# The last three groups of a pipelined transformer layer get instruction sequences of their own

### What is the reference?

```python
h = concat([cls_tok, tok(x)], axis=1)                      # (64, 38, 256)
h = h + attn(layernorm(h))
h = h + ffn(layernorm(h))

# attn: inner width 512, 4 heads of 128
x_mlstm, z = split(x @ W_up); x_act = silu(causal_conv4(x_mlstm) + conv_b)
q, k, v = headwise(x_act, Wq), headwise(x_act, Wk), headwise(x_mlstm, Wv)
ig, fg = gates(concat([q, k, v]))
logD = cumsum-differences(log_sigmoid(fg)) + ig, causal    # (38 x 38) a head
C = q k^T / sqrt(128) * exp(logD - rowmax(logD))
h = (C / (max(|C.sum|, exp(-rowmax)) + 1e-6)) @ v          # then normalised a head
out = ((hn * norm_w + skip * x_act) * silu(z)) @ W_down

# ffn: shared SwiGLU (256-512-256) plus one of 32 experts (same sizes) a row
e = argmax(x @ gate_w); xs = x * sigmoid(max(x @ gate_w))
out = swiglu(x, shared) + swiglu(xs, routed[e])
```

### Which lines change?

The general order now serves the first eight steps only. Steps 9 and 10 are written out on each engine. On TensorE the heads follow the decay and the products of older groups stand behind them; the second half of the shared down product and the feed-forward rows of the older group move behind pieces of the next step. Three instead of two head tiles of each of the last two groups are normalised on ScalarE. Banks for the transposed rows and ranks of the last two groups change, and in the last step VectorE has the score and the rank ahead of the first product of gate and up.

```diff
-            for n in range(G + 3):
+            for n in range(G):
                 step(group(n), group(n - 1), group(n - 2), group(n - 3))
+        near, next_last, last = (Group(n, n % 2) for n in range(G - 3, G))
         def rank_bank(m):
-            return ab[0] if m.n == G - 1 else mb[1]
+            return {G - 2: fb[0], G - 1: ab[0]}.get(m.n, mb[1])
+        def xn2_banks(m):
+            return fb if m.n >= G - 2 else mb
+        def by_act(n):
+            return NT * NH // 2 * n + NH * max(0, n - (G - 2))
+        def by_dve(n):
+            return NT // 2 * n - max(0, n - (G - 2))
...
@@ GpSimd @@
             pipeline(pool, step)
+            step(None, last, next_last, near)
+            step(None, None, last, next_last)
+            rstd2_of(last)
+            sort.base_put(pool, next_last.n)
+            xs_put(last)
+            number(last)
...
@@ ScalarE, step 10 @@
+            a, m = last, next_last
+            q_of(a)
...
+            exp_m_d(a)
+            tanh_score(m)
+            skip_of(a)
+            silu_g_of(m, 0)
+            head_norm(a, 0)
+            silu_g_of(m, 1)
+            head_norm(a, 1)
+            silu_g_of(m, 2)
+            head_norm(a, 2)
+            silu_g_of(m, 3)
+            score_rows(m)
+            ffn_t_of(m, (0,))
+            att_t_of(a, (0,))
+            ffn_t_of(m, (1,))
...
@@ VectorE, step 9 @@
+            f, a, m = last, next_last, near
...
+            last_channel(a, 1)
+            expert_act(m, 1)
+            conv_of(f, 0, (1,))
+            last_channel(a, 2)
+            head_norm(a, 3)
+            last_channel(a, 3)
+            rank_of(m)
+            state(a)
+            past_of(m)
+            expert_act(m, 2)
+            conv_of(f, 0, (2, 3))
+            conv_of(f, 1, (1,))
+            expert_act(m, 3)
+            conv_of(f, 1, (2, 3))
+            h2_of(a)
+            mixed_gates(f)
...
@@ VectorE, last step @@
             def last_group(split):
-                m = Group(G - 1, (G - 1) % 2)
+                m = last
                 ln2_stats(m)
+                base_of(next_last)
                 xn2_of(m)
                 xn2_lo_of(m)
                 route(m)
                 choose(m)
-                expert_act(m, 0)
                 score_of(m)
                 rank_of(m)
+                expert_act(m, 0)
+                past_of(m)
...
@@ TensorE @@
+            f, a, m = last, next_last, near
+            q_of(a, range(1, NH))
+            h_rows_of(f)
+            scores(a, 0)
...
+            v_of(a, 2)
+            to_columns(mb, xn2, s_xn2, m.n, s_xn2t_mm)
+            f_sums(a)
+            v_of(a, 3)
+            gates_t(a)
+            up(f, 0)
+            tops_t(a)
+            decay(a, 0)
+            decay(a, 1)
+            decay(a, 2)
+            decay(a, 3)
+            route(m)
+            up(f, 1)
+            heads(a, 0)
+            heads(a, 1)
+            gate_up(m, 0)
+            heads(a, 2)
+            heads(a, 3)
+            up(f, 2)
+            up(f, 3)
+            gate_up(m, 1)
+            up(f, 4)
+            up(f, 5)
+            ranks(m)
+            mixed_gates(f)
+            up(f, 6)
+            heads_t(a)
+            up(f, 7)
+            gate_up(m, 2)
+            down(a)
+            gate_up(m, 3)
+            att_rows(a)
+            shared_down(m, (0,))
+
+            a, m = last, next_last
+            q_of(a, range(NH))
+            scores(a, 0)
...
+            v_of(a, 0)
+            shared_down(near, (1,))
+            v_of(a, 1)
+            to_columns(fb, xn2, s_xn2, m.n, s_xn2t_mm)
+            v_of(a, 2)
+            f_sums(a)
+            v_of(a, 3)
+            gates_t(a)
+            ffn_rows(near)
+            tops_t(a)
+            decay(a, 0)
...
+            decay(a, 3)
+            route(m)
+            heads(a, 0)
+            heads(a, 1)
+            heads(a, 2)
+            heads(a, 3)
+            gate_up(m, 0)
+            gate_up(m, 1)
+            ranks(m)
+            gate_up(m, 2)
+            gate_up(m, 3)
+            heads_t(a)
+            shared_down(m, (0,))
+            down(a)
+            att_rows(a)
+            shared_down(m, (1,))
+            ffn_rows(m)
```

More of the change, by code:

```diff
@@ L300, in group @@
                 return Group(g, g % 2) if 0 <= g < G else None
-            for n in range(G + 3):
+            for n in range(G):
                 step(group(n), group(n - 1), group(n - 2), group(n - 3))
+        near, next_last, last = (Group(n, n % 2) for n in range(G - 3, G))
         def rank_bank(m):
-            return ab[0] if m.n == G - 1 else mb[1]
-        def final(e, f, a):
-            return not (e or f or a)
+            return {G - 2: fb[0], G - 1: ab[0]}.get(m.n, mb[1])
[5 more added lines that the diff above has]
+            return NT // 2 * n - max(0, n - (G - 2))
         @block.sync
@@ L333, in clear_zones, with xs_out, base_out @@
                 sp.dma_start(dram.listed.rearrange("(p k) o -> p (k o)", p=SLOT), unlisted).then_inc(s_zone, 16)
-            def step(e, f, a, m):
[L336 to L347, removed]
+            def xs_out(m):
+                sp.wait_ge(s_xs, NT * m.n + NT)
+                dst = dram.xs[m.n * GT:(m.n + 1) * GT, :].rearrange("(j p) d -> p j d", p=R)
+                sp.dma_start(dst, xs_rows[:]).then_inc(s_xs_out, 16)
+            def base_out(m):
+                sp.wait_ge(s_base, 2 * m.n + 2)
+                dst = dram.base[m.n * GT:(m.n + 1) * GT, :].rearrange("(j p) d -> p j d", p=R)
+                sp.dma_start(dst, base_rows[:, :, 0:D]).then_inc(s_base_out, 16)
+            def step(e, f, a, m):
+                if m:
+                    xs_out(m)
+                    base_out(m)
+                if e.n < G - 1:
                     load_patches(Group(e.n + 1, 1 - e.p))
-                if e is not None and e.n == 1:
+                if e.n == 1:
                     clear_zones()
             pipeline(sp, step)
+            xs_out(near)
+            base_out(near)
+            xs_out(next_last)
             def last_rows(which):
@@ L357, in last_rows @@
                     sort.first_loads(sp, w_exp)
+                    base_out(next_last)
                 elif which == 1:
-                    sp.wait_ge(s_xs, NT * G)
-                    dst = dram.xs[(G - 1) * GT:, :].rearrange("(j p) d -> p j d", p=R)
-                    sp.dma_start(dst, xs_rows[:]).then_inc(s_xs_out, 16)
-                else:
-                    sp.wait_ge(s_base, 2 * G)
-                    dst = dram.base[(G - 1) * GT:, :].rearrange("(j p) d -> p j d", p=R)
-                    sp.dma_start(dst, base_rows[:, :, 0:D]).then_inc(s_base_out, 16)
+                    xs_out(last)
+                else:
+                    base_out(last)
             sort.last_rows = last_rows
@@ L567, in head_norm, with att_t_of @@
                                    scale=rstd_h[:, j, h:h + 1]).then_inc(s_hn_act, 1)
-            def att_t_of(a):
-                for c in range(KD):
+            def att_t_of(a, halves=range(KD)):
+                for c in halves:
                     act.wait_ge(s_wd_mm, KD * a.n + c + 1)
@@ L577, in xn2_t_of @@
                     act.wait_ge(s_xn2t_mm, KD * m.n + c + 1)
-                    copy(xn2_hi[:, c, :], mb[c][:, 0:GT]).then_inc(s_xn2t, 1)
+                    copy(xn2_hi[:, c, :], xn2_banks(m)[c][:, 0:GT]).then_inc(s_xn2t, 1)
             def tanh_score(m):
@@ L595, in silu_g_of, with ffn_t_of @@
                 act.activation(silu_g[:, k % 2, :], mb[0][:, 0:GT], ACT.Silu).then_inc(s_sg, 1)
-            def ffn_t_of(m):
-                for c in range(KD):
+            def ffn_t_of(m, halves=range(KD)):
+                for c in halves:
                     act.wait_ge(s_sd_mm, KD * m.n + c + 1)
@@ L602, in step @@
             def step(e, f, a, m):
-                if final(e, f, a):
-                    return
                 if a: q_of(a)
@@ L652, in _ @@
             pipeline(act, step)
+            f, a, m = last, next_last, near
+            q_of(a)
+            h_rows_of(f)
+            c_t_of(a, 0)
+            c_t_of(a, 1)
+            c_t_of(a, 2)
+            c_t_of(a, 3)
+            v_of(a, 0)
+            log_f(a)
+            v_of(a, 1)
+            xn_t_of(f)
+            v_of(a, 2)
+            xn2_t_of(m)
+            v_of(a, 3)
+            decay(a, 0)
+            decay(a, 1)
+            xm_of(f, 0)
+            decay(a, 2)
+            decay(a, 3)
+            xm_of(f, 1)
+            exp_m_d(a)
+            tanh_score(m)
+            silu_g_of(m, 0)
+            skip_of(a)
+            xm_of(f, 2)
+            head_norm(a, 0)
+            xm_of(f, 3)
+            silu_g_of(m, 1)
+            head_norm(a, 1)
+            silu_z_of(f, 0)
+            silu_z_of(f, 1)
+            head_norm(a, 2)
+            silu_z_of(f, 2)
+            silu_z_of(f, 3)
+            silu_g_of(m, 2)
+            score_rows(m)
+            att_t_of(a)
+            silu_g_of(m, 3)
```

(157 more changed lines are left out.)

### What did one profiled run look like?

The page is one execution under the profiler, slowest core; times in us unless marked ns, Lnnn a source line. Parts: engine busy times, 40 slices in busy tenths (PEclk is TensorE's granted clock), DMA queues, the critical chain, the costliest instruction groups (busy, mean ns, idle before and its releaser), DMA issues.

```text
span 729.3 us, 11752 instructions
## 1 busy us (share of the span) xinstructions
PE 651.3 (89%) x4013; PEld 546.4 (75%) x4013; DVE 471.1 (65%) x1529; ACT 390.4 (54%) x856; POOL 229.1 (31%) x249
## 2 busy tenths in 40 slices
PE   5799889999999999999999878858899999999992
PEld 3777768878878878878878857736678888888782
DVE  0543776876876876876876854556576767777670
ACT  0338638529529529529529518304366666666550
POOL 3000110143143143143143133145326666422541
PEclk9699899999999999999999977977999999999997
DMA  8239110020020020020010010026599999989860
GB/s 300 78 104 362 50 50 1 19 84 18 18 84 19 18 84 19 18 84 18 19 35 19 18 33 16 18 58 241 161 409 383 383 373 380 369 294 388 296 237 15
DMA packets 46260, 101.69 MB, mean 139 GB/s; under 512 B 10951, under 2 KB 32245, under 8 KB 41328
## 3 DMA queue, kind: packets, MB, share of 16 engines
q1 hardware_dynamic: 35184, 89.07, 33.9%
q0 software_dynamic: 9488, 8.52, 4.5%
q10 hardware_dynamic: 1520, 3.23, 1.3%
HBM read 80.17 MB, written 23.32 MB: 142 GB/s over the span
## 4 chain that ended last, share of the span: by engine, by line
PE 69%; DVE 14%; ACT 6%; issue 4%; POOL 3%; DMA 3%; SPq 0%; DVEq 0%; POOLq 0%
PE bank L1154 14%; PE bank L1922 14%; PE bank L1941 8%; PE bank L1277 5%; PE bank L1122 5%; PE bank L1256 3%; DVE stats_h L859 3%; PE bank L1180 2%; PE bank L1218 2%; POOL rstd_h L421 2%; PE bank L1930 2%; PE bank L1249 2%; PE bank L1266 2%; DVE h L902 1%; DMA bg<-b_zone_dram 1%
## 5 line engine op out<-in xcount | busy, mean ns | idle before, releaser
L421 POOL TENSOR_TENSOR rstd_h<-var_h,minus_half 76x4 f32<-76x4 f32 x32 | 32.3, 1010 | 227.0 <-DVE var_h L873 227.0
L1122 PE MATMUL bank<-patch,lin_w 128*128 128x288 f32 x192 | 52.7, 429 | 10.0 <-DMA col_t<-cols 7.8
L1922 PE MATMUL bank<-w_hi,x_hi 128*128 128x512 f32 x148 | 56.5, 463 | 3.2 <-DVE x_lo L1824 2.9
L1741 POOL DMA_INDIRECT out<-rows,bg x32 | 37.7, 1180 | 68.4 <-DVE rows L1812 61.4
L468 ACT ACTIVATE att_t<-bank 128x304 f32<-128x304 f32 x16 | 6.8, 424 | 92.9 <-PE bank L1277 92.2
L1122 PEld LDWEIGHTS bank<-patch,lin_w 128*128 128x128 f32 x192 | 37.3, 200 | 22.3 <-POOL v L398 7.8
L777 DVE SCALAR_TENSOR_TENSOR y<-xm,conv_t,y 128x296 f32<-128x296 f32 (+2 forms) x96 | 43.7, 511 | 10.2 <-ACT xm L468 10.2
L1922 PE MATMUL bank<-w_lo,x_hi 128*128 128x512 f32 x148 | 46.3, 394 | 0.0
L1922 PE MATMUL bank<-w_hi,x_lo 128*128 128x512 f32 x148 | 46.1, 393 | 0.0
L1848 DVE TENSOR_TENSOR act_e<-silu_e,bank 128x512 f32<-128x512 f32 x37 | 25.4, 687 | 29.4 <-PE bank L1922 29.4
L1818 DVE TENSOR_TENSOR w_lo<-wts,w_hi 128x1024 fp32r<-128x1024 f32 x36 | 43.1, 1218 | 0.6 <-ACT w_hi L1870 0.5
(11 more groups left out here) (249 smaller groups left out, 1793.4 us busy)
## 6 DMA issues: line engine op xcount, KB each, us to landing
wts<-w_exp SPq DMA_DIRECT2D x18, 1024.0 KB, 9.9
x_act<-w_exp SPq DMA_DIRECT2D x10, 1024.0 KB
silu_z<-w_exp SPq DMA_DIRECT2D x9, 1024.0 KB, 9.6
wts_down<-w_exp SPq DMA_DIRECT2D x18, 512.0 KB, 8.0
patch<-patches SPq DMA_DIRECT2D x8, 864.0 KB, 6.6
down_w<-w_exp SPq DMA_DIRECT2D x10, 512.0 KB, 8.3
lin_w<-w_exp SPq DMA_DIRECT2D x9, 512.0 KB, 9.1
b_zone_dram<-act_t SPq DMA_DIRECT2D x1, 4160.0 KB, 28.0
```

What stands on the lines that cost most here:

```text
L421: pool.tensor_tensor(rstd_h[:, j, :], var_h[:, j, :], minus_half[:], ALU.pow).then_inc(s_rstdh, 1)
L1122: last = pe.matmul(fb[c][:, 0:GS * N], lin_w[:, k, c * 128:(c + 1) * 128], patch[:, k, :], start=(k == 0), stop=(k == KF - 1))
L1741: pool.indirect_dma_start(out, bass.IndirectOffsetOnAxis(ap=rows_at, axis=0), rows[:, k % 4, :], None, bounds_check=T - 1, oob_is_err=Fals ...
L1922: last = pe.matmul(banks[2 + 2 * e + u][:, :], x[:, e, c * SLOT:(c + 1) * SLOT], w[:, e, u, c * I:(c + 1) * I], start=(n == 0), stop=(n == ...
```

### How long did it take before?

| | before |
|---|---|
| median of 3 runs | 728.7 us (727.11 to 731.2) |
| profiled execution | 731.04 us |
| its span | 729.3 us |
| PE busy | 651.3 us (89%) |
| DVE busy | 471.1 us (65%) |
| ACT busy | 390.4 us (54%) |
| POOL busy | 229.1 us (31%) |
| chain that ended last | PE 69%; DVE 14%; ACT 6%; issue 4%; POOL 3%; DMA 3% |

### What was predicted before the run?

TensorE sets the pace in the last three steps, waiting for VectorE and GpSimd in their tails while its clock falls. Gains of 5 + 6 + 3 = 14 us, all on the path, give 715 us, range 706 to 724.

### What happened to the run time?

New time over old: 0.9747, so faster.

The kernel after takes 712.0 us (median of 4 runs, 711.18 to 713.3), the kernel before 728.61 us beside it. The ratio is 0.9747, 95% interval 0.9724 to 0.977; the medians are 16.6 us apart, which by itself is a ratio of 0.9772, so the gain is known to about 2 us. The profiled execution of after took 711.18 us with a span of 709.5 us, that of before 731.04 us with 729.3 us.

A forecast was written before the change was run, and what follows sets the result against it.

The forecast's parts named there:

- First step: First of the last three pipeline steps: of 7.4 us tail excess and 2.1 us idle before it, 8 back, less 3.
- a gate chain without cover: Log, sums and scan, which had up products over them, now stand bare in the first of the three steps: costs 3 us.
- Second step: Second of the last three steps: of 9 us excess 6 back, less 1 for heads awaiting weights, plus 1 from half-clock stretch.
- the third term: Last of the three pipeline steps: 3 us from filled idle time and an earlier score.
- the half-clock stretch: At 447 to 457 us (0.52), behind small products that stay, in the second of the three steps: 1 us back.
- Last step: Last of the three pipeline steps, before the expert slots: 3 us from filled idle time and an earlier score.
- One head tile less on VectorE: On VectorE in the changed steps: one head tile less takes 0.68 us less there.
- The clock: TensorE's granted clock falls in the tails: 7.6 us of full-clock work in 15 us, 9.0 us in 18 us.
- The way to 731 us: Bare gate chain, late convolutions, low clock and waiting base addition spend the gains: about 731 us; no chance of its own.

### Why was the prediction right, and which of its steps missed?

The forecast was 715 us (706 to 724), faster with a chance of 0.84; measured were 712.0 us against 728.61 us. The direction and the mechanism were right. The sum had a term for each of the last three steps of the pipeline, 5, 6 and 3 us; by the two profiles they measured 8.3, 6.4 and 2.9 us, if the idle time ahead of the last group's transposes is counted in the third, where the forecast put it. The mis-sized term is the first: it took off 3 us for a cost that was not paid.

**The main cause.** In the last two attention steps TensorE waited ahead of the transposes of heads, of the attention's down product and of the feed-forward rows (4.0, 3.5 and 4.0 us over the two steps); of these 11.5 us 2.1 are left. Two orders had to change together: VectorE takes the head statistics among the activations of the older group and not behind them, and TensorE keeps up and gate products of other groups to run meanwhile. With both orders and the feed-forward tail in its old place the kernel takes 718.4 us, 10.0 us less than before. With the statistics put back behind the activations, and the transposes of heads and what hangs on them put behind the products accordingly, all else as in the changed kernel, it takes 736.8 us, and TensorE stands 11.5 and 11.2 us ahead of the transposes of heads. With VectorE's order alone in the old kernel it takes 730.4 us: the wait for the heads is gone, but waits for activations and ranks replace it. The other part is the deferral of half the shared down product and the feed-forward rows into the next step; without it the kernel is 6.4 us slower, and waits of 4.4 us (for the last group's normalised rows) and 1.8 us (for the attention's state) are back.

Ready work behind a waiting instruction of the same engine was no help in the old kernel: in the second step VectorE stood idle for 5.20 us until 462.4 us for an activation, the last heads were done at 460.7 us, and their statistics began at 467.4 us, behind the fourth activation. In the first step these were 404.9 and 413.0 us, and there VectorE worked for 6.9 of the 8.1 us at what stood ahead. The Trainium skill, "TensorE: Matmul & The Clock Gate", section "Architectural detail: the array is 16× 32×32, not 1× 128×128", says that ScalarE and VectorE are strict first in, first out queues; the trace agrees, as VectorE stood idle for the last 1.8 of the 5.20 us with finished heads and started none of their statistics.

**What held.** The forecast took the tails of the steps as the place of the gain and the idle time ahead of transposes and down products as its body. In the profiles TensorE's idle time falls by 4.0 us in the first step and 9.7 us in the second, and a higher clock in them gives 4.2 us.

**First step: 8 us back, less 3 us for a gate chain without cover, 5 in all; measured 8.3 us.** The 3 us for the gate chain were never paid: the largest wait around it in the new kernel is 0.33 us, where the decay now follows the scores by 10.0 us (14 us before), since value products and transposes cover it. That 8 us came back is in part luck. Some 3 us of the 8.3 are work that only moved to the next step, and the step itself gave 5.3 us, since a wait of 2.05 us for an activation, ahead of the rank products, was not foreseen, and behind it TensorE ran from 406 to 414 us at a granted clock of 0.57. The split between the steps is itself uncertain: with two head tiles on ScalarE in place of three, at the same time in all, the profile has the first step 1.7 us shorter and the second 1.6 us longer.

**Second step: 6 us; measured 9.5 us, of which 3.1 are the item of the third term, and with about 3 us more work in the step.** The body of this term, the tail, came: of the wait of 1.83 us ahead of the feed-forward rows 0.51 us is left, that of 1.75 us ahead of the down product is gone, that ahead of the transposes fell from 2.37 to 1.39 us, and the down product takes 4.26 us where it took 6.58. The term did not mention that the work moved in has to be paid for, some 3 us, nor that there were waits outside the tail to hold it: the 2.0 us ahead of the gate transposes are gone, and of the 4.4 us ahead of the last group's transposes 3.1. The 1 us that was to come back from the half-clock stretch did not: it was 447 to 457 us at 0.52 and is now 441 to 451 us at 0.50. Heads waited 0.58 us for their weights, where 1 us was forecast. So 6.4 us beside 6 is a near hit of the whole and not of its parts.

**Last step: 3 us from filled idle time and an earlier score; the score brought nothing.** The filled idle time came, 3.1 us of it, ahead of the last group's routing products. From there to the first expert transposes it takes 19.64 us before and 19.85 us after. The scaled rows are ready 6.6 us behind the first routing product where they were ready 8.5 us behind it, but the first scatter comes 8.6 us behind it, and came 8.7 before. The scatter also needs the places that the ranks give. In both kernels the rank products stand 5.9 us behind the routing products on TensorE and the places are ready 7.8 and 7.7 us behind them; in the new kernel these are what the trace names as awaited:

```profile
504.84 1.74 POOL L1528 DMA_INDIRECT x_zone_dram<-xs_rows,spot  x1 [6.50 <-ACT xs_rows L589]
```

```profile
483.83 2.13 POOL L1796 DMA_INDIRECT x_zone_dram<-xs_rows,spot  x1 [5.62 <-DVE spot L1054]
```

TensorE is besides busy for 17.3 and 17.6 us of this stretch, and its feed-forward rows end just ahead of the expert transposes in both kernels. Behind that, where the forecast had the slots run as before, the profile of the changed kernel is 0.9 us longer.

**One head tile less on VectorE, 0.68 us a step.** With two tiles on ScalarE in place of three the kernel takes 711.7 us, so this part is worth nothing that can be measured.

**The clock.** The forecast counted some of the half-clock work in the tails as time to get back. Products that nobody reads, put into the old kernel's waits, raised the granted clock of the tails from 0.66 to 0.89 and from 0.81 to 1.00, and no difference in time was resolved (728.6 us beside 729.3 us, ratio 0.9934 to 1.0027). The clock alone is not the main cause: a gain of 10 us or more, as it would then be, lies far outside the interval. A gain of the 4.2 us that the two profiles show lies inside it, and whether those come in every execution was not tested.

**The other side.** The way to 731 us was that the bare gate chain and the late convolutions hold up TensorE and that the base addition ahead of the last normalisation waits. The base addition did wait 0.86 us and put off the normalisation by about 0.6 us (its statistics were ready at 471.5 us, it began at 472.1 us); the rest did not come.

### What carries over to other kernels?

When a chain of small operations on one engine stands bare at the end of a pipelined step, look at two queues: that engine's, for ready pieces of the chain that stand behind less urgent work, and TensorE's, for products left over to run meanwhile. Changing the first alone only moved the wait here (730.4 us), and leaving the first late under the second's new order was worse than before (736.8 us). What has no one waiting for it (here the shared feed-forward's tail) is best kept as filler for the next bare chain. Before one result is made earlier, look at what else its user waits for: here the scaled rows came 1.9 us sooner, and the scatter that also needs the ranks 0.1 us.

### What did the runs show of the hardware that was not expected?

Half-clock stretches do not stay in one place. In the kernel before, the granted clock was 0.51 from 420 to 428 us, behind a wait of 2.13 us and with one of 1.59 us in it, and 0.50 from 448 to 456 us, after small products with one wait of 1.98 us. In the changed kernel the latter lies at 441 to 451 us:

```profile
420.00:428.00 8.00, 4.66 (x26) 3.66 (x25) 6.12 (x20) 0.00 (x0) 5.84 (x7) 0.51 0.21 55
448.00:456.00 8.00, 8.00 (x39) 6.57 (x39) 4.26 (x24) 7.05 (x22) 0.00 (x0) 0.50 0.00 0
```

```profile
441.00:451.00 10.00, 9.42 (x41) 9.04 (x42) 7.30 (x51) 4.68 (x11) 4.30 (x4) 0.50 0.13 38
```

With the waits of the tails filled, the second of the old kernel's stretches reached in one execution from 444 to 464 us at 0.50. In the changed kernel a stretch at 0.50 follows the 2.05 us wait (408 to 412 us); in the profile with two head tiles on ScalarE that wait is absent and the same products ran at full clock, but heads and gate products ahead of them, from about 395 to 401 us, ran at half. The old kernel with filled waits took between 724.0 and 732.7 us in its six executions.

The first products of the program (24 records in the trace) took 9.06 us in the profile before and 7.50 us in the profile after, with the same instructions, and 7.97 to 9.06 us in the six others. The Trainium skill, "TensorE: Matmul & The Clock Gate", section "What's actually happening", says that the products run at the low clock at a kernel's start vary in number from run to run. Whether that is the reason here no run shows: the granted clock is given as 1.00 over these products in both profiles. So a difference of 1 or 2 us between two single profiles says nothing of the order of the work.
